# An LSTM layer with a residual: x and h transposed in groups of 32 rows inside one loop, and one signal from GpSimd for each projection piece

## What was changed

The end of a block is gone: TensorE has one loop of 64 bodies. At the first step of a body, between the gates and the projection piece, it transposes the four slots of h directly (32 rows), and `hist` is gone. After the piece of the third step it transposes 32 rows of x, loaded for it; ScalarE copies them into a part of `xT_next` before the gates of the fourth step. Once per block GpSimd copies `xT_next` to `xT`. The waits of a projection piece (for the copy out of PSUM, the loaded piece, the transposed x) are taken by GpSimd, which gives TensorE one signal per step, by a memset of one element or by that copy. VectorE adds x to h once per body, on 32 partitions, and the load and the store of `y` are per body too. The first step's h in each body now waits for the transposes of h, since it writes the first slot. The wait for the early seed is gone; the one for the late seed stays.

```diff
@@ sync
+            def load_quad(g):
+                t0 = FIRST + BLOCK + BODY * g
+                t0, t1 = (t0, min(t0 + BODY, T)) if t0 < T else (T - BODY, T)
+                sp.dma_start(x_quad[0:(t1 - t0) * N, :], x_steps[t0:t1]).then_inc(x_quad_loaded, 16)
...
+            for w in range(NBODY):
+                for s in range(BODY):
+                    t = BODY * w + s
+                    if t + BODY < T:
                         sp.wait_ge(piece_done, NM + t + 1)
+                        load_piece(t + BODY)
+                    if s == 0 and w + 2 < NBODY:
+                        load_y(w + 2)
+                    if s == 2 and w > 0:
+                        store_y(w - 1)
+                    if s == 2 and w + 1 < NBODY:
+                        sp.wait_ge(x_turned, w + 3)
+                        load_quad(w + 1)
@@ gpsimd
+            for w in range(NBODY):
+                for s in range(BODY):
+                    t = BODY * w + s
+                    if s == 2:
+                        pool.wait_ge(x_quad_loaded, 16 * (w + 1))
+                        if w > 0:
+                            pool.wait_ge(y_ready, w)
+                    if t % NC == 0:
+                        pool.wait_ge(xproj_ready, BLOCK + t)
+                    pool.wait_ge(piece_loaded[s], 16 * (w + 1))
+                    if t % BLOCK == 0:
+                        pool.wait_ge(x_copied, t + 1)
+                    if t % BLOCK == 0 and t > 0:
+                        pool.wait_ge(piece_done, NM + t)
+                        nc.gpsimd.tensor_copy(xT[:, :, :], xT_next[:, :, :]).then_inc(piece_go, 1)
+                    else:
+                        nc.gpsimd.memset(signal[:, t:t + 1], 0.0).then_inc(piece_go, 1)
@@ scalar
-            def keep_h(group):
...
+            def copy_quad(w):
+                act.wait_ge(x_turned, w + 3)
+                nc.scalar.copy(xT_next[:, :, QUAD * (w % PER):QUAD * (w % PER + 1)],
+                               turn_ps[:, 0:NC * QUAD].rearrange("p (c r) -> p c r", c=NC)).then_inc(x_copied, BODY)
...
             for t in range(T):
-                if t and t % KEPT == 0:
-                    keep_h(t // KEPT - 1)
+                if t % BODY == BODY - 1:
+                    copy_quad(t // BODY)
@@ vector
+            def add_x(w):
+                dve.wait_ge(y_loaded[w % 4], 16 * (w // 4 + 1))
+                dve.wait_ge(h_turned, NC * (w + 2))
+                nc.vector.tensor_tensor(y[:, w, :], turn_ps[0:QUAD, H_AT:H_AT + D], y[:, w, :], ALU.add).then_inc(y_ready, 1)
...
                 def hidden(c):
                     dve.wait_ge(factors_ready[c], t + 1)
+                    if t % BODY == 0:
+
+                        dve.wait_ge(h_turned, NC * (t // BODY) + c + 1)
...
-                    if s == BLOCK - 1:
-                        copy_xT(k + 3)
-                    if s == 2 and k >= 1:
-                        if k == 1:
-                            dve.wait_ge(y_loaded, 16 * (NBLK + 1))
-                        add_x(k - 1)
...
+                    if s % BODY == 0 and (k or s):
+                        add_x(PER * k + s // BODY - 1)
+            add_x(NBODY - 1)
@@ tensor
+            def turn_quad():
+                for c in range(NC):
+                    last = nc.tensor.transpose(turn_ps[:, QUAD * c:QUAD * (c + 1)], x_quad[:, P * c:P * (c + 1)],
+                                               ident[0:QUAD, 0:QUAD])
+                last.then_inc(x_turned, 1)
+
             def turn_h():
                 for c in range(NC):
-                    last = nc.tensor.transpose(turn_ps[:, H_AT + P * c:H_AT + P * (c + 1)],
-                                               hist[:, c, :, :].rearrange("p t n -> p (t n)"), ident[:, :])
-                last.then_inc(h_turned, 1)
+                    nc.tensor.transpose(turn_ps[0:QUAD, H_AT + P * c:H_AT + P * (c + 1)],
+                                        h[:, c, :, :].rearrange("p t n -> p (t n)"), ident[:, :]).then_inc(h_turned, 1)
...
                 pe.wait_ge(h_ready[0], t + (s + 1))
-                pe.wait_ge(early_seeded, t + (s + 1))
...
-                pe.wait_ge(late_seeded, t + (s + 1))
+                pe.wait_ge(seeded, t + (s + 1))
...
+                if s == 0:
+                    turn_h()
                 c = s % NC
-                if c == 0:
-                    pe.wait_ge(xproj_ready, t + (BLOCK + s))
-                if s == 0:
-                    pe.wait_ge(xT_ready, t0 + 2 * BLOCK)
-                pe.wait_ge(piece_loaded[z], 4 * t + 16 * (s // KEPT + 1))
-                last = nc.tensor.matmul(proj_ps[:, 0:P], wx_piece[z][:, :], xT[:, c, :], start=(c == 0), stop=(c == NC - 1),
+                pe.wait_ge(piece_go, t + (s + 1))
+                last = nc.tensor.matmul(proj_ps[:, 0:P], wx_piece[s][:, :], xT[:, c, :], start=(c == 0), stop=(c == NC - 1),
                                         skip_group_check=True)
                 last.then_inc(piece_done, 1)
+                if s == 2:
+                    turn_quad()
...
-            with pe.Fori(0, T, BLOCK) as t0:
-                with pe.Fori(t0, t0 + BLOCK, BODY) as t:
-                    for s in range(BODY):
-                        step(t0, t, s)
-                pe.wait_ge(hist_ready, t0 + (BLOCK - KEPT))
-                turn_h()
-                pe.wait_ge(x_rows_loaded, t0 + 2 * BLOCK)
-                turn_x()
+            with pe.Fori(0, T, BODY) as t:
+                for s in range(BODY):
+                    step(t, s)
```

More of the change, by code:

```diff
@@ L23, in lstm_residual_kernel @@
     BODY = 4
-    KEPT = 4
-    TURNS = BLOCK // KEPT
-    W = KEPT * N
+    NBODY = T // BODY
+    QUAD = BODY * N
+    PER = BLOCK // BODY
+    W = QUAD
     LEAD = 2
@@ L57, in lstm_residual_kernel @@
         wh = sb("wh", [P, NC, 4 * HID])
-        wx_piece = [sb(f"wx_piece{s}", [P, P]) for s in range(KEPT)]
+        wx_piece = [sb(f"wx_piece{s}", [P, P]) for s in range(BODY)]
         b_in = sb("b_in", [NM, P])
@@ L66, in lstm_residual_kernel @@
         xT_first = sb("xT_first", [P, NC, FIRST * N])
+        x_quad = sb("x_quad", [QUAD, D])
         xT = sb("xT", [P, NC, P])
+        xT_next = sb("xT_next", [P, NC, P])
+        signal = sb("signal", [1, T])
         xproj_lead = sb("xproj_lead", [P, LEAD, STEP])
         xproj = [sb(f"xproj{i}", [P, BLOCK, STEP]) for i in range(2)]
[L71 to L74, removed]
+        y = sb("y", [QUAD, NBODY, D])
+        h = sb("h", [P, NC, BODY, N])
         f_gate = sb("f_gate", [P, NC, N])
@@ L86, in preact @@
         def preact(t, bank, count):
-            at = N * ((t - 1) % KEPT)
+            at = N * ((t - 1) % BODY)
             return gates_ps[:, bank, 0:2 * W].rearrange("p (g w) -> p g w", w=W)[:, 0:count, at:at + N]
@@ L113, in lstm_residual_kernel @@
         x_rows_loaded = sem("x_rows_loaded")
-        y_loaded = sem("y_loaded")
-        piece_loaded = [sem(f"piece_loaded{s}") for s in range(KEPT)]
+        x_quad_loaded = sem("x_quad_loaded")
+        y_loaded = [sem(f"y_loaded{i}") for i in range(4)]
+        piece_loaded = [sem(f"piece_loaded{s}") for s in range(BODY)]
         y_stored = sem("y_stored")
@@ L121, in lstm_residual_kernel @@
         x_turned = sem("x_turned")
-        xT_ready = sem("xT_ready")
+        xT_first_set = sem("xT_first_set")
+        x_copied = sem("x_copied")
+        piece_go = sem("piece_go")
         piece_done = sem("piece_done")
         xproj_ready = sem("xproj_ready")
-        early_seeded = sem("early_seeded")
-        late_seeded = sem("late_seeded")
+        seeded = sem("seeded")
         f_done = [sem(f"f_done{c}") for c in range(NC)]
@@ L136, in lstm_residual_kernel @@
         h_ready = [sem(f"h_ready{c}") for c in range(NC)]
-        hist_ready = sem("hist_ready")
         h_turned = sem("h_turned")
@@ L144, in _, with load_y, store_y @@
         def _(sp):
[L145 to L149, removed]
+            def load_quad(g):
+                t0 = FIRST + BLOCK + BODY * g
+                t0, t1 = (t0, min(t0 + BODY, T)) if t0 < T else (T - BODY, T)
+                sp.dma_start(x_quad[0:(t1 - t0) * N, :], x_steps[t0:t1]).then_inc(x_quad_loaded, 16)
+            def load_y(w):
+                sp.dma_start(y[:, w, :], x_steps[BODY * w:BODY * (w + 1)]).then_inc(y_loaded[w % 4], 16)
+            def store_y(w):
+                sp.wait_ge(y_ready, w + 1)
+                sp.dma_start(out_steps[BODY * w:BODY * (w + 1)], y[:, w, :]).then_inc(y_stored, 16)
             def load_piece(i):
                 m, c = divmod(i % (NM * NC), NC)
-                sp.dma_start(wx_piece[i % KEPT][:, :], Wx[P * c:P * (c + 1), P * m:P * (m + 1)]
-                             ).then_inc(piece_loaded[i % KEPT], 16)
+                sp.dma_start(wx_piece[i % BODY][:, :], Wx[P * c:P * (c + 1), P * m:P * (m + 1)]
+                             ).then_inc(piece_loaded[i % BODY], 16)
             sp.dma_start(x_first[:, :], x_steps[0:BLOCK]).then_inc(x_first_loaded, 16)
@@ L160, in _ @@
```

(111 more changed lines are left out.)

10 lines of the change are left out of this document (removed).

## What the kernel has to compute

```python
def _lstm(x, h0, Wx, Wh, b):
    H = h0.shape[1]
    xW = jnp.einsum('ntd,dk->ntk', x, Wx) + b
    c0 = jnp.zeros_like(h0)
    def step(carry, xw_t):
        prev_h, prev_c = carry
        a = xw_t + prev_h @ Wh
        i = jax.nn.sigmoid(a[:, :H])
        f = jax.nn.sigmoid(a[:, H:2 * H])
        o = jax.nn.sigmoid(a[:, 2 * H:3 * H])
        g = jnp.tanh(a[:, 3 * H:])
        next_c = f * prev_c + i * g
        next_h = o * jnp.tanh(next_c)
        return ((next_h, next_c), next_h)
    _, hs = jax.lax.scan(step, (h0, c0), jnp.swapaxes(xW, 0, 1))
    return jnp.swapaxes(hs, 0, 1)

return x + _lstm(x, cond_1024, Wx, Wh, b)
```

## The kernel as it stood

| | |
|---|---|
| time, median of 3 | 501.96 us |
| the profiled execution, its own time | 503.71 us |
| its span in the trace | 501.9 us |
| TensorE matmul busy | 484.4 us (97%) |
| TensorE weight load busy | 423.1 us (84%) |
| ScalarE busy | 355.3 us (71%) |
| VectorE busy | 306.3 us (61%) |
| GpSimd busy | 0.7 us (0%) |
| mean granted TensorE clock | 0.983 |

### Its profile

How to read it: one execution, slowest core, us unless ns; L and a number is a source line. 1 busy time by engine, 2 the same in 40 slices (tenths; PEclk the granted TensorE clock), 3 DMA queues, 4 the chain that set the end, 5 groups by cost and what they waited for, 6 DMA issues and landing times.

```text
span 501.9 us, 72823 instructions
## 1 busy us (share of the span) xinstructions
PE 484.4 (97%) x33419; PEld 423.1 (84%) x33419; DVE 306.3 (61%) x1733; ACT 355.3 (71%) x2625; POOL 0.7 (0%) x6
## 2 busy tenths in 40 slices
PE   7789999999999999999999999999999999999996
PEld 7678888888888888888888888888888888888885
DVE  3446666666666566666666666666666666666665
ACT  1357777776777777776777777777777777777774
POOL 0000000000000000000000000000000000000000
PEclk9769999999999999999999999999999999999999
DMA  8311111211111121111111111121111112111110
GB/s 271 116 40 36 44 44 37 58 38 44 48 48 48 32 58 38 48 48 43 47 38 47 46 44 48 39 56 38 43 48 47 47 33 57 37 46 48 42 47 23
DMA packets 44679, 25.82 MB, mean 51 GB/s; under 512 B 4972, under 2 KB 44124, under 8 KB 44636
## 3 DMA queue, kind: packets, MB, share of 16 engines
q1 hardware_dynamic: 44204, 23.85, 16.8%
q10 hardware_dynamic: 432, 1.57, 0.9%
HBM read 23.31 MB, written 2.10 MB: 51 GB/s over the span
## 4 chain that ended last, share of the span: by engine, by line
PE 89%; ACT 5%; issue 2%; DVE 1%; DMA 1%; SPq 0%; DVEq 0%
PE gates_ps L366 66%; PE proj_ps L403 20%; ACT scan L232 2%; DMA x_lead<-in_x_dram 1%; ACT f_gate L228 1%; DVE h L291 1%; ACT o_gate L236 1%; PE gates_ps L435 1%; ACT tanh_c L240 1%; PE turn_ps L353 1%; PE turn_ps L358 1%; ACT gates_ps L212 1%; DVE xproj L266 0%; PE gates_ps L409 0%; PE proj_ps L435 0%
## 5 line engine op out<-in xcount | busy, mean ns | idle before, releaser
L366 PEld LDWEIGHTS gates_ps<-h,wh 128*32 128x32 f32 x32768 | 327.2, 110 | 52.2 <-DVE h L291 35.8
L366 PE MATMUL gates_ps<-h,wh 128*32 128x32 f32 (+1 forms) x32768 | 355.8, 193 | 6.9 <-issue 3.2
L228 ACT ACTIVATE f_gate<-gates_ps 128x8 f32<-128x8 f32 x512 | 91.0, 178 | 107.0 <-PE gates_ps L366 105.5
L282 DVE TENSOR_TENSOR scan<-f_gate,states 128x8 f32<-128x8 f32 x512 | 81.7, 160 | 118.4 <-ACT f_gate L228 118.4
L403 PE MATMUL proj_ps<-xT,wx_piece 128*128 128x128 f32 x512 | 124.8, 326 | 2.0
L286 DVE TENSOR_TENSOR_SCAN states<-scan 128x24 f32<-128x24 f32 x512 | 106.4, 208 | 29.9 <-ACT scan L232 0.9
L240 ACT ACTIVATE tanh_c<-states 128x8 f32<-128x8 f32 x512 | 108.7, 212 | 0.1
L291 DVE TENSOR_TENSOR h<-o_gate,tanh_c 128x8 f32<-128x8 f32 x512 | 85.9, 168 | 31.9
L212 ACT COPY gates_ps<-xproj 128x48 f32<-128x48 f32 x508 | 101.5, 200 | 0.0
L232 ACT ACTIVATE scan<-gates_ps 128x16 f32<-128x16 f32 x512 | 98.7, 193 | 3.9
L403 PEld LDWEIGHTS proj_ps<-xT,wx_piece 128*128 128x128 f32 x512 | 76.8, 189 | 16.7 <-issue 0.8
(11 more groups left out here) (45 smaller groups left out, 32.3 us busy)
## 6 DMA issues: line engine op xcount, KB each, us to landing
wx_piece<-in_L_cond_Wx_dram SPq DMA_DIRECT2D x256, 64.0 KB, 1.9
y<-in_x_dram SPq DMA_DIRECT2D x15, 128.0 KB
out_dram<-y SPq DMA_DIRECT2D x15, 128.0 KB
x_rows<-in_x_dram SPq DMA_DIRECT2D x14, 128.0 KB
wx<-in_L_cond_Wx_dram ACTq DMA_DIRECT2D x2, 512.0 KB, 4.1
wh<-in_L_cond_Wh_dram ACTq DMA_DIRECT2D x1, 512.0 KB, 6.5
wh<-in_L_cond_Wh_dram SPq DMA_DIRECT2D x1, 512.0 KB, 6.8
x_rows<-in_x_dram SPq DMA_DIRECT2D x3, 112.0 KB
```

What stands on the lines that cost most here:

```text
L228: nc.scalar.activation(f_gate[:, c:c + 1, :], preact(t, 2 * c, 1), ACT.Sigmoid).then_inc(f_ready[c], 1)
L282: nc.vector.tensor_tensor(scan_add(c)[:, 2, :], f_gate[:, c, :], c_of(c), ALU.mult).then_inc(scan_ready[c], 1)
L366: last = nc.tensor.matmul(gates_ps[cols * j:cols * (j + 1), bank, at:at + N * (z1 - z0)], wh[:, c, col:col + cols], h[:, c, z0:z1, :].rear ...
```

## Measured

The edit cost 4.9% of the run time.

The changed kernel takes 527.00 us (median of four, 525.56 to 527.53) against 502.16 us for the kernel before on the same chip: a ratio of 1.0486, 95% interval 1.0455 to 1.0517. It is 24.8 us slower. The profiled execution took 526.96 us with a span of 524.2 us; the mean granted TensorE clock is 0.983, as before.

What follows compares the result with a forecast made beforehand. The prediction took the recurrence to bound the kernel, TensorE only just inside it. Sum: 502 - 8 (block end) - 3.5 (early seed) + 5 (h transposes) + 2.5 (x transposes) = 498, stated as 498.5 us, from 490 to 507.

Steps and rivals of the forecast that it cites:

- The pair for x: Two transposes of x at each body's third step, moving 32 columns: 0.04 us each time, 2.5 us added.
- the 0.19: Idle time, in us, of the weight load waiting for h in a steady step, taken as free for more TensorE work.
- The pair for h: Two transposes of h at each body's first step, already bound by TensorE: 0.08 us each, 64 times, 5 us added.
- the wait on the early seed: Wait between h and each step's first matmul, taken away: 10 to 20 ns, 256 times, 3 to 4 us saved.
- the end of block: Next gates' weights loaded 0.5 us too late after four transposes and issue; removing it saves 16 x 0.5, 8 us.
- GpSimd and the off-path work: GpSimd's signals and copy have over a microsecond; VectorE's adds and ScalarE's copies fall where both idle; no cost counted.
- The strongest way to slower: At bodies' first steps GpSimd's signal or h's transposes come late, neither pair hides: 22 us in, 8 out, 516 us.

## Looking back

### Why the prediction was wrong

The prediction said 498.5 us, within 490 to 507, and a gain; the kernel took 527.0 against 502.2, 4.9% slower.

**The main cause was not in the sum at all: the DMAs of a body.** The prediction priced TensorE, ScalarE, VectorE and GpSimd, and put at nothing, without a word, the lines of the diff that turned one load of x rows and one store of y per block, with all loads of y ahead of the loop, into a load of x, a load of y and a store of y per body. About 1.0 to 1.2 us after such an issue a semaphore of TensorE's matmuls comes up to 0.2 us late. The recurrence goes through them (gates, o_gate, h, gates), with hardly any slack, so the delay goes into the time of the step. With the loads of x and y taken out of the loop and the stores gathered into 28 in place of 64, all transposes kept, the changed kernel took 509.8 us: 17.2 of the 24.8 us. Put the other way, one such load of 32 KB per body added to the kernel before, with its data unused, took it from 502.7 to 512.0 us. Of the three issues of a body two do the harm: the load of y, 0.41 us into the second step, and the store, 0.24 into the fourth. No late semaphore follows the load of x, issued 0.93 into the fourth step; where this load came at 0.24, in the changed kernel with y's loads moved ahead of the loop, it did harm too (a step of 1.97 us). The effect was to be seen in the trace of before: there, in the steps in which x's load and y's store were issued, the semaphores of the output gates were late by about 0.14 us, the first of them 1.02 us after the issue, and the median periods of those two steps, the third and the eighth of a block, were 1.88 and 1.89 us, not 1.79. Two issues per block hid that in the average.

**"The pair for x fits nearly into the 0.19, 0.04 each": mis-sized.** It cost 0.165 us a body, 10.6 us and not 2.5; the third step fell by that much when the changed kernel was run without this pair (512.9 us). The moving side has only 32 columns, but in the trace of the changed kernel the pair starts 0.42 after the projection's matmul (261.94 to 262.36) and the gates' matmuls follow 0.23 behind the pair. 0.65 us from projection to gates stood against 0.49 in a step that waits for h. The prediction counted the columns, and took the room of the weight loads' idle for the room of the whole path.

**"The pair for h, 0.08 at each first step; h waits for its transposes only about as long as it waits anyway": the size nearly right, the wait wrong.** The first step lost 0.12 us a body; without the pair in the loop the kernel took 518.4 us, 8.6 less, against the 5 of the sum. But the 0.12 is h's wait: in the first step h starts 0.147 us after its factors are there, in every other 0.024, and the next gates wait for h as in a plain step. So part of this term's nearness is luck: it was worked out as TensorE's work. What that work would cost without h's wait was not tried.

**"10 to 20 ns for the wait on the early seed, 3 to 4 us": not there.** A second step, where neither the transposes nor a late semaphore lengthens the time, takes 1.79 us before and 1.79 with the loads taken out. A wait on a semaphore that is long satisfied, behind the one that binds, was free here.

**"8 us for the end of block": right.** The step with the block's end had a median of 2.32 us, 0.53 over a plain one, 16 times, and it is gone. Against it stand 0.12 and 0.165 us, 64 times, 18 us: the two pairs of transposes, done four times as often, cost twice what the block's end did. So even with most DMAs gone the change loses: 509.8 against 503.3 us, of which the eleven stores left at a bad place make up some 2 us (an estimate: 0.17 in their step and 0.04 in the next, eleven times).

**GpSimd and the off-path work: no cost, as forecast, but less margin.** The prediction gave GpSimd's signals more than a microsecond; in the third step the signal comes 0.50 us ahead of the projection's weights in the median and 0.21 at the least, in the first 0.77. TensorE waits for GpSimd nowhere in the loop. VectorE's adds and ScalarE's copies fell where both idle. The strongest way to slower gave 516 us, by a late signal or late transposes of h and by pairs that do not hide. The transposes of h did come late, by 0.12 us; the signal did not; the pair for h cost 0.12 and not 0.22, that for x 0.165 and not 0.12; and the DMAs were missing there as well.

### What to carry to other kernels

Where a kernel is bound by a chain of semaphores from step to step, count DMA issues as work on that chain, not by bytes: look at the steps one microsecond behind an issue of each kind, and multiply what they lose by the new count. Look also at where in the step the issue falls: here the same store cost 0.17 us at 0.24 into a step and nothing at 0.62. Splitting a rare block of work into small pieces pays only if each piece, with its switching, fits into room measured on the same path; compare start to start, not the idle of one queue. Where a small piece also guards a buffer, as the transposes of h guard its slot, look at who waits for it. And loads moved ahead of a loop can cost more there, by their form: 2 MB of y in four DMAs kept TensorE in issue for 25 us, while the kernel before loads the same 2 MB there in 17 DMAs, with 3.2 us of issue in all.

### What the runs showed of the hardware

A DMA that touches nothing of a matmul's data can delay the matmul's semaphore. In the changed kernel the last matmul of a second step begins 1.18 us into the step, but its semaphore comes at 1.64 us and not at 1.44 when a load of 32 rows of x was issued at 0.41. 64 such loads, added to the kernel before, cost 9.3 us, 64 loads of 32 rows of Wx nothing (502.6 against 503.3 us).

The place counts. With the single loads and stores of x's pattern issued at 0.24 us into the step, the semaphore for the input gates of the second half, due at 1.12, comes at 1.33 or 1.34 in the median; issued at 0.61 or 0.62, all semaphores of the step are on time, the last of them 0.83 us after the issue (in the run with no loads per body, and in the one with y's loads ahead of the loop; a gathered store was issued just ahead each time). So between about 0.9 and 1.2 us after an issue a semaphore was held back, and where none was due then nothing was lost. This is read from a few placings, not from a run made for it.

What in the pattern does it stays open. The rows of x have two strides in memory (steps and sequences), those of Wx one; the issue takes 0.65 us for the first, 0.43 for the second. Two strides are not enough: the gathered stores have two as well, on the side of the output, with 128 rows of 1 KB; they are issued in 0.33 us and delay nothing at the place where a single store to the same tensor, issued in 0.63, does. (On the SBUF side they take 8 partitions, the single store 32.) So for the stores it is not the tensor either. In these runs late semaphores go with issues of 0.56 us and more, and not with those of 0.33 and 0.43. The order of the strides differs too: in x's pattern neighbouring rows are of different sequences, 256 KB apart, in the gathered stores 4 KB. The trace also shows five semaphore updates per spare load of x rows and sixteen per spare load of Wx rows. The Trainium skill ("DMA: Bandwidth & Descriptors", section "Why a DMA increments its semaphore by 16 and not by 1") says why: a DMA runs on the largest number of engines up to 16 that divides the slowest dimension of both sides, here 4, and the issuing sequencer writes the rest of the increment itself; the trace agrees, four updates and one. But the block-wide load of x before shows sixteen updates, an issue of 0.56 us, and late semaphores too, by 0.14 us, so the small number of engines is not needed for the effect. Whether it is the order of the strides or the long issue, and for the loads the tensor, was not tried; nor was issuing these DMAs from another engine.
